# Cross attention: a head's outputs folded at tile 34 of the next head, and six of sixteen fours of maxima at other places

## What was changed

A pair (tile, place) says where a thing is put; BEFORE and BEHIND mean ahead of and after the value group that falls due at that tile. The outputs of the head before move from tile 10 to tile 34. Of the fours of maxima, (5, BEFORE), (8, BEHIND), (11, BEFORE), (38, BEFORE), (57, BEFORE) and (62, BEFORE) become (2, BEHIND), (8, BEFORE), (11, BEHIND), (35, BEHIND), (56, BEFORE) and (59, BEHIND); the other ten and the turn stay. All engines follow the same lists.

```diff
-    MAXIMA_AT = [(1, BEFORE), (5, BEFORE), (8, BEHIND), (11, BEFORE), (14, BEHIND), (20, BEFORE), (23, BEHIND), (29, BEFORE),
-                 (32, BEHIND), (38, BEFORE), (41, BEFORE), (44, BEHIND), (50, BEFORE), (54, BEFORE), (57, BEFORE), (62, BEFORE)]
-    TURN_AT, OUT_AT = (53, BEHIND), (10, BEFORE)
+    MAXIMA_AT = [(1, BEFORE), (2, BEHIND), (8, BEFORE), (11, BEHIND), (14, BEHIND), (20, BEFORE), (23, BEHIND), (29, BEFORE),
+                 (32, BEHIND), (35, BEHIND), (41, BEFORE), (44, BEHIND), (50, BEFORE), (54, BEFORE), (56, BEFORE), (59, BEHIND)]
+    TURN_AT, OUT_AT = (53, BEHIND), (34, BEFORE)
```

## What the kernel has to compute

```python
qm, km, vm = (split_heads(a @ W.T + b) for ...)      # 16 heads, width 32
scores = jnp.einsum('bnlh,bnph->bnlp', qm, km) / np.sqrt(32)
scores = jnp.where(mask, scores, -1e8)
attn = jax.nn.softmax(scores, axis=-1)               # over 8192 context rows
out = jnp.einsum('bnlp,bnph->bnlh', attn, vm)
```

## Where the time went without the edit

| | before |
|---|---|
| time, median of 3 runs | 1912.91 us (1897.79 to 1971.93) |
| the profiled execution's own time | 1895.74 us |
| its span, slowest core | 1894.0 us (cores 1880.4 to 1894.0) |
| granted TensorE clock, by core | 0.953 to 0.958 |
| PE busy | 1721.4 us, 91% |
| DVE busy | 1190.3 us, 63% |
| ACT busy | 978.8 us, 52% |
| POOL busy | 837.4 us, 44% |
| window 770.8 to 823.5 us (one head): PE, DVE, ACT, POOL busy | 51.17, 38.25, 35.03, 48.73 of 52.70 us |
| idle time of PE ahead of L515, put down to DVE, in 650 to 1150 us | 14.7 us, 29 times |

### One profiled run, no edit

The page is one execution under the profiler, slowest core; times in us unless marked ns, Lnnn a source line. Parts: engine busy times, 40 slices in busy tenths (PEclk is TensorE's granted clock), DMA queues, the critical chain, the costliest instruction groups (busy, mean ns, idle before and its releaser), DMA issues. The chain is left out here.

```text
span 1894.0 us, 24636 instructions; the slowest of 8 cores (1880.4 to 1894.0 us)
## 1 busy us (share of the span) xinstructions
PE 1721.4 (91%) x9270; PEld 1018.3 (54%) x9270; DVE 1190.3 (63%) x1286; ACT 978.8 (52%) x1565; POOL 837.4 (44%) x398
## 2 busy tenths in 40 slices
PE   4999879999999999999999999996979983599999
PEld 2788667774333333333333333334856763378887
DVE  4576624444777677777777777725437745677776
ACT  2234223334666666666666666673315531266675
POOL 0000000004989988999999999971016611000000
PEclk9999989999999999999999999998989996699999
DMA  5699987557654445454544445311733405069995
GB/s 168 224 282 293 301 199 215 178 167 173 140 111 92 94 104 122 105 122 105 122 105 97 96 102 123 86 42 45 259 92 104 131 1 200 6 208 333 337 332 196
DMA packets 171098, 294.15 MB, mean 155 GB/s; under 512 B 14114, under 2 KB 92578, under 8 KB 157602
## 3 DMA queue, kind: packets, MB, share of 16 engines
q1 hardware_dynamic: 170980, 292.58, 54.9%
HBM read 231.37 MB, written 61.16 MB: 154 GB/s over the span
## 5 line engine op out<-in xcount | busy, mean ns | idle before, releaser
L697 DVE CUSTOM_DVE_ANT_0 ps<-ps,xa_bias 128x2048 f32<-128x2048 f32 x256 | 588.7, 2300 | 280.8 <-PE ps L515 280.8
L685 POOL TENSOR_TENSOR xa_sums<-xa_p,xa_sums 128x1024 f32<-128x1024 f32 x294 | 699.0, 2378 | 77.0 <-ACT xa_p L664 40.7
L664 ACT ACTIVATE xa_p<-ps 128x512 f32<-128x512 f32 x1024 | 543.4, 598 | 265.3 <-PE ps L558 261.1
L574 PE MATMUL ps<-xa_p,xa_v 128*32 128x512 f32 x2048 | 377.3, 612 | 0.0
L576 PE MATMUL ps<-xa_p,xa_ones 128*32 128x512 f32 x704 | 372.9, 612 | 0.0
L558 PE MATMUL ps<-xa_q,xa_k 98*128 98x512 f32 x1024 | 347.9, 439 | 1.0 <-ACT xa_q L634 0.7
L558 PEld LDWEIGHTS ps<-xa_q,xa_k 98*128 98x128 f32 x1024 | 167.8, 189 | 266.3 <-ACT xa_p L664 221.3
L685 POOL TENSOR_TENSOR xa_sums<-xa_p 128x1024 f32<-128x1024 f32 x16 | 38.2, 2386 | 451.2 <-ACT xa_p L664 451.1
L515 PE MATMUL ps<-xa_km,xa_qm 32*128 32x512 f32 x1024 | 130.4, 498 | 23.5 <-DVE xa_mx L697 23.5
L595 PE MATMUL ps<-w_wv_hi,xa_k 128*128 128x512 f32 x512 | 132.8, 402 | 20.0 <-DVE xa_k L714 20.0
L1489 DVE TENSOR_TENSOR ex_w_lo<-m_parts,ex_w_hi 128x2048 fp32r<-128x2048 f32 x64 | 146.0, 2282 | 2.2 <-ACT ex_w_hi L1462 2.2
(11 more groups left out here) (201 smaller groups left out, 2309.0 us busy)
## 6 DMA issues: line engine op xcount, KB each, us to landing
m_parts<-in_w_gate_up SPq DMA_DIRECT2D x64, 1024.0 KB, 7.6
xa_k<-scr_k SPq DMA_DIRECT2D x192, 256.0 KB
c_raw<-in_ctx SPq DMA_DIRECT2D x32, 1024.0 KB, 11.7
xa_km<-scr_k SPq DMA_DIRECT2D x64, 256.0 KB, 5.8
scr_v<-xa_p SPq DMA_DIRECT2D x16, 1024.0 KB, 5.7
xa_v<-scr_v SPq DMA_DIRECT2D x32, 512.0 KB, 8.7
scr_k<-proj_khi SPq DMA_DIRECT2D x15, 1024.0 KB, 10.0
scr_k<-proj_klo SPq DMA_DIRECT2D x15, 1024.0 KB, 13.0
```

Source lines behind the costliest of these rows:

```text
L574: nc.tensor.matmul(g["ps"][j * XD:(j + 1) * XD, O, :], m["v"][:, n % 2, tile, :], weights(n, tile), start=(group == 0), stop=(tile + 3 >= ...
L664: nc.scalar.activation(m["p"][:, pair % RING, tile % 2 * BANK:(tile % 2 + 1) * BANK], g["ps"][:, SCORES + slot_of["score", n, tile] % SBAN ...
L685: nc.gpsimd.tensor_tensor(mine, m["p"][:, pair % RING, :], mine if i > 1 else m["p"][:, (n * PAIRS + on_pool[n][0]) % RING, :], ALU.add).t ...
L697: nc.vector.tensor_tensor_reduce(out=products, in0=products, in1=m["bias"][:, c].rearrange("p r x -> p (r x)"), scale=1.0, scalar=-3.0e38, ...
```

## Forecast, written ahead of the run

TensorE was taken to bound a head; moved stalls summed to -0.1 to +0.3 us per head, +0 to +4 us over fifteen heads, with no added clock falls. Forecast no change: 1898 us, range 1880 to 1918.

## On the chip

Run time went up by 1.3%.

| | before | after |
|---|---|---|
| time, median of 6 runs each | 1900.25 us (1895.68 to 1971.93) | 1926.11 us (1923.47 to 1927.75) |
| ratio, 95% interval | | 1.0129 (1.0095 to 1.0163) |
| profiled execution, its span | 1895.74 us, 1894.0 us | 1927.75 us, 1926.0 us |
| granted TensorE clock, by core | 0.953 to 0.958 | 0.937 to 0.943 |

The kernel is slower by 1.3%, outside the range that was forecast.

A forecast was written before the change was run, and what follows sets the result against it.

The forecast's parts named there:

- The bound: Cross attention: TensorE bounds a head, 52.80 us where undisturbed; POOL fills 51.5 us of that and only follows TensorE.
- the 2.51 us of the prediction: GpSimd (POOL) in each head: 20 sums of about 2.51 us each, estimated from the timeline.
- The idle stretch: Between the fours at tiles 54 and 56: only two scores are left, so TensorE idles some 1.9 us.
- The stall of 0.6 us between the fours at 11 and 14: Tiles 11 to 14, without the fold between them: some 0.6 us lost per head.
- the ones ahead of tiles 1, 41 and 57: TensorE stalls at tiles 1, 41 and 57, about 0.57, 0.6 and 0.38 us per head: claimed to go.
- The 0.3 us behind tile 2: The four moved to right behind tile 2: some 0.3 us lost per head.
- the clock had fallen in four heads, 1.6 us each: Kernel before, just after the fold's narrow matmuls: clock falls cost 1.6 us a head; without them it gains 6 us.
- the unlikely side: New idle 1.9 us, or fold at tile 34, lowers the clock every head: 24 us less 6, about 1917 us; no separate chance.
- -0.1 to +0.3: Whole head, followed tile by tile: net change in us per head, +0 to +4 us over fifteen heads.
- 1.55 us of stalls that go: Gained per head: stalls of about 0.57 us ahead of tile 1, 0.6 at tile 41 and 0.38 at tile 57.
- 2.8 us that come: Lost per head: some 1.9 us between tiles 54 and 56, 0.6 at 11 to 14, 0.3 behind tile 2.
- work held behind a stall: After the new stalls in a head: work held behind them then runs without a wait; no separate size given.

## Looking back

### Why the prediction was wrong

**Main cause.** The change leaves only two scores of TensorE between the four at tile 54 and the next at tile 56, so TensorE idles 1.79 us in every head until VectorE has read the banks, and with that its clock falls to 1.2 GHz for 3.4 us, in some heads 6.8 us. On all eight cores together this happened in 112 of 112 heads. On the slowest core 58.0 us of the heads ran at the lower level, against 13.7 us before; half of the difference, 22 us, is the most that this can have cost of the 32 us between the spans (1894.0 and 1926.0 us). It is shown by an experiment: seven matmuls that nobody needs were put into the idle stretch, and the fours still started as late as before. The clock stayed up there, and 1926.11 became 1911.24 us (1.0129 and 1.0073 of the kernel before).

**The bound, right.** The prediction named TensorE as what bounds a head, with GpSimd following it. Each kernel bears it out: a head grew with TensorE's waits and its clock, while GpSimd's 20 sums of a head stayed at 2.38 us each (the 2.51 us of the prediction is from the start of one to the start of the next).

**The idle stretch, right.** It forecast 1.9 us between the fours at 54 and 56, though the times that it took this from, 812.9 and 814.7, give 1.8; 1.79 us were measured. The stall of 0.6 us between the fours at 11 and 14 came too (0.57 us), and the ones ahead of tiles 1, 41 and 57 went. The 0.3 us behind tile 2 did not come as a wait.

**The step that failed: the new idle stretch was given no fall of the clock.** The prediction saw that the clock had fallen in four heads, 1.6 us each, and it named the new idle stretch as what could bring it down in every head, at 1917 us. But it kept this as the unlikely side, and its 1898 us has no more falls than before: the clock's part of the sum is nothing, with no reason given. What was measured is 14 falls on the slowest core, at most 22 us more than the kernel before lost. That the size of one fall was priced about right, and that the losing side was named, is to its credit (24 us for fifteen heads, against at most 29 us for fourteen); the choice between the two sides was wrong.

The trace of the kernel before spoke for that side. In its first head there is no fold yet, so nothing stands between the fours at tiles 8 and 11 but three scores. Timeline of TensorE and windows (stretch, us, busy time of the engines, PEclk, DMA share, GB/s), slowest core:

```profile
450.44 0.97 PE L558 MATMUL ps<-xa_q,xa_k 98*128 98x512 f32 x3
452.98 0.51 PE L515 MATMUL ps<-xa_km,xa_qm 32*128 32x512 f32 x4 [1.57 <-DVE xa_mx L697]
```

```profile
451.00:453.00 2.00, 0.43 (x6) 0.02 (x4) 1.93 (x2) 1.56 (x3) 1.56 (x2) 1.00 1.07 214
454.80:458.20 3.40, 3.40 (x15) 0.76 (x13) 1.10 (x2) 1.57 (x3) 2.27 (x2) 0.50 1.07 215
```

TensorE idles 1.57 us at clock 1.00, and within 2 us of the end of the idle stretch the clock is down. It falls there on six of the eight cores of that trace. From the first head's end to the last head the kernel before has no idle stretch of TensorE over 0.6 us, and none of them is followed by a fall unless a fold stands there too. With only the fold moved to tile 34, 1.57 us of idleness at tile 11 came in every head, and the clock fell within 1.9 us of its end in 89 of 120 cases over the eight cores.

**The second step: the order of work cost 0.7 us a head, not -0.1 to +0.3.** With the stretch filled and the clock up a head takes 53.6 us against 52.9. The prediction listed 1.55 us of stalls that go and 2.8 us that come, and then took most of the difference back, as work held behind a stall would run without a wait afterwards. That did not happen: TensorE's waits went from 1.53 to 2.36 us a head (16.8 and 26.1 us in eleven heads), 0.8 us more, and nearly all of it is in the head's time. Of the waits behind the 1.79 us only the two at 57 and 1 could be saved, and those were counted already. With the stretch filled, the fours behind tile 56 started 3.33 and 3.23 us apart (711.42, 714.75, 717.98), and not the 2.97 us that VectorE needs, because TensorE's own work between them is longer than that. Over fourteen heads this is 10 us where 0 to 4 had been forecast.

**What the moves do one by one.** The fold moved alone gave 1957.06 us, the last two fours alone 1958.59 us, both far worse than the change as a whole at 1926.11 us. Moving the fold opens a gap at tile 11 that the moved first fours close; with those and the fold moved, but the last two fours at their old tiles, the kernel took 1907.03 us. So the last two fours are the costly part of the change, 19 us of its 26 by these medians, 15 of 25 by the ratios to the kernel before (1.0129 and 1.0051). The parts do not simply add up: with the last two fours put back the clock falls behind the fold in up to eleven heads of a core, and in the changed kernel behind none.

The Trainium skill bears on this in "TensorE: Matmul & The Clock Gate", Part 1: "the default state is throttled, and activity releases the throttle." By that rule a stall of TensorE has a price beyond its length. The traces agree on both: idle for 1.79 us at clock 1.00, then 3.4 us at 0.51, and with matmuls in place of the idleness no fall. They also show falls behind the fold, with TensorE busy for all of the 4.00 us ahead, so a full busy column is no proof against a fall. The Trainium skill's page "Perfetto Trace Analysis", section "Identifying the Most-Contended Engine", warns that matmul busy time is no good measure of how near the limit a kernel is; here PE was busy for 19 us more in the slower kernel, which agrees.

### What to carry to other kernels

When work is moved out of a place on the bounding engine, ask what was hiding behind it: here a fold of 1.7 us was hiding VectorE's reading, and moving it alone cost 59 us. Waits of TensorE like the 1.57 and 1.79 us of these traces should be priced at their length plus the slow matmuls behind them (3.4 us at half speed, some 1.6 us a time); the three waits of 0.38 to 0.58 us a head in the kernel before did not bring that. If the wait can't be avoided, useful or even useless wide matmuls inside it can be the cheaper way (seven of 512 columns here), and the view of windows with its clock column tells which case one has.

### What the runs showed of the hardware

- The clock also falls with no idle time at all, behind the fold's sixteen matmuls of 33 columns and of one column (1.7 us of them): from 1.00 to 0.57 in the stretch 688 to 692 us of the kernel with the last fours put back. TensorE counts as busy for the whole 4.00 us ahead of it.
- The same program falls in different heads on different cores of one execution: 6.8 us at the lower level on core 2 and 40.9 us on core 7, with spans of 1891.4 and 1905.9 us. What decides between them was not found; no run here separates it. The slowest core sets the time, so it is the 1905.9 us that counts.
- A fall lasted 3.4 us in most heads and 6.8 us in others, with one and the same idle stretch of 1.79 us. The two differ in when the clock fell. On the eight cores of the changed kernel all 28 falls of 6.8 us began while TensorE still stood idle, 0.11 to 0.53 us before the four started; of the 84 falls of 3.4 us, 83 began with the four already running and one 0.04 us before it. An early one, in which the four starts at 654.50:

```profile
654.50 0.80 PE L515 MATMUL ps<-xa_km,xa_qm 32*128 32x512 f32 x4 [1.79 <-DVE xa_mx L697]
```

```profile
654.00:660.80 6.80, 6.30 (x27) 1.79 (x27) 2.81 (x4) 1.57 (x3) 5.39 (x3) 0.50 0.00 0
```

- With the last two fours moved alone, nearly every head had the early kind, which is one reason why it cost more than the whole change. Why some falls behind the fold last 6.8 us too was not found.
